# Rows stored unscaled with their statistics, weight splitting on VectorE, and a second token group of seven tiles

## The chip, the cores and the metric

The kernel runs on one core of a Trainium2 chip (trn2). The metric is the device time of one execution in microseconds (us). A core has TensorE (matrix products, PE), VectorE (DVE), ScalarE (ACT), GpSimd (POOL) and SyncE (SP). Each runs its own instruction stream in order; they meet only at semaphores. SyncE issues most of the transfers, ScalarE the stores of expert results, GpSimd every indirect (gather and scatter) transfer.

## The reference

6250 nodes (padded to 49 tiles of 128) with 256 features go through a graph step and then a mixture of 8 experts, of which each node uses two. Only edges 0 to 6249 matter, one for each node.

```python
# graph step, on h = layernorm(x)
xt = (h @ weight).reshape(-1, 4, 64)
alpha = softmax(leaky_relu(xt[src]·attn_l + xt[dst]·attn_r, 0.01), over the 4 heads)
x = x + repeat(sum over heads of alpha[n] * xt[dst[n]], 4 times)
# experts, on g = layernorm(x)
probs = softmax(g @ gate_w + gate_b); top 2 of 8, with their probabilities as weights
x = x + sum over the two experts of prob * (gelu(g @ W1 + b1) @ W2 + b2)
```

## The kernel before

**Table stage.** TensorE turns each 128-row tile of x and multiplies it by `wcat` (256 x 308: the projection with the mean already taken out, the attention scores, the gate logits). ScalarE copies the product out of PSUM and, in the same instruction, scales each row by 1/std of its own row (`a_scale`), so that `transformed_rows` in HBM (the table) holds finished rows. The 1/std comes from VectorE: `seven(g)` takes the statistics of seven tiles (`bn_stats`), 11 small dependent instructions of a reciprocal root (`rstd`), and then raises `a_rstd`, on which ScalarE waits at the first of each seven tiles. `product_out` writes into one of three chunk buffers (4 tiles, 3 tiles, 4, 3, ...); GpSimd's `copy_chunk` takes the scores and logits out of the chunk into `alxg`, SyncE stores the chunk in the table, and the fourth chunk after it may then reuse the buffer. The small array `src_scores` (four numbers for each row) is stored once for every seven tiles.

The items that TensorE and ScalarE work through in this stage are listed in `ITEMS`: 14 of them are the gathered rows of the first seven tiles (group 0, which does not wait for the table, and takes x itself through indirect transfers), 49 are tiles for the table. Item numbers from 17 on are tile number + 14.

**Weights.** Each expert's W1 and W2 are split in a high part (ScalarE, `split_high`, between items) and a low part (GpSimd, `split_low`, one expert after each of the first 8 chunk copies), each a 128 x 1024 instruction.

**Groups.** The nodes are routed in groups of tiles, `SIZES`. A group needs its gathered table rows, then on VectorE a chain: scores, softmax over heads (exponential on ScalarE), weighting (L995), sums (L1001, L1005), addition to x (L1013), on ScalarE the squares (L667), a reciprocal root, logits, the best two experts, on TensorE the ranks, and then positions (`posi`, L1081), from which GpSimd scatters the normalised rows into `dispatched_rows` ordered by expert. `full_tiles` then tells which 128-row tiles of an expert are complete (`ti`). Group 0 goes through this chain inside the table stage. GpSimd's program in between is: `copy_chunk(0)` to `(8)`, the 14 scatters of group 0, `copy_chunk(9)` to `(13)`, wait for all stores, then for each group g: gathers up to and including group g+1, scatters of group g.

**Expert stage.** 105 tiles j run through a software pipeline. In iteration j TensorE does `turn_x(j+1)`, the second product of tile j-2, `turn_h(j-1)` and the first product of tile j+1; ScalarE `x_high(j+1)`, `gelu(j)`, `h_high(j-1)`; VectorE `x_low(j+1)` (L1139) and `h_low(j-1)` (L1144). `READY` says after which group which tiles can be loaded: here tiles 0 to 6 after group 0, 7 to 14 after group 1, 15 to 20 after group 2. The chains of groups 1 to 9 are cut in pieces and put between these by `PLAN`: for each group the iteration at which it starts, and for VectorE and ScalarE a list with one pair for each iteration: so many pieces ahead of `h_low` (on ScalarE ahead of `gelu`), so many behind it. The last group must be complete (positions, 8 padding stores `pads` on SyncE) before tile 57 can be loaded.

**End.** The two expert results of each node are gathered, weighted and added, and the result is stored.

The change touches `SIZES`, `FULL`, `PLAN` and its tables (L31 to L44), `seven` (L832), `stats` (L826), `split_low` (L550), `copy_chunk` (L557), `gathers` (L563), `product_out` (L637), `group` (L942) and the order of calls at L1113 to L1135, SyncE's order from L338 to L406 and ScalarE's item list at L691 to L708.

## Time and profile before

| | |
|---|---|
| median of 3 runs | 700.23 us (698.8 to 701.14) |
| the profiled execution | 701.63 us, of which the span of the trace is 699.9 us |
| mean granted TensorE clock | 0.894 of full speed |
| busy share of the span | TensorE 77%, VectorE 55%, ScalarE 45%, GpSimd 49% |
| table stage, to the first gather from the table | 0 to 161 us, TensorE busy 101 us |
| chain that ended last | TensorE 46%, VectorE 15%, no visible wait 12%, ScalarE 9%, DMA 7%, GpSimd 5% |

The busy shares are means over stages with different limits. The chain of work that ended last passes through every engine, so the question is at each place which engine was waited for. A timeline row gives start, duration, engine, source line, operation, tile and count, and in square brackets the idle time before it and what released it.

### The profile page before, as it was taken

How to read it: one execution, taken by the hardware profiler on the slowest of the kernel's cores; microseconds unless marked ns; L12 is line 12 of the kernel's file. 1: busy time of each engine (PE TensorE's matmuls, PEld its weight loads, DVE VectorE, ACT ScalarE, POOL GpSimd, SP SyncE). 2: the span in 40 equal slices, each digit the busy share in tenths (PEclk: the TensorE clock that was granted, in tenths of full speed). 3: DMA queues.
4: the chain of work that ended last, by engine and by line, in shares of the span. 5: the costliest groups of instructions: out<-in, count | busy, mean ns of one | idle time of the engine just before them, and what ended most of it. 6: DMA issues, size and time to landing. Idle time of an engine off the chain costs nothing.

```text
span 699.9 us, 13557 instructions
## 1 busy us (share of the span) xinstructions
...
## 2 busy tenths in 40 slices
...
GB/s 258 229 87 329 149 214 77 204 159 122 49 61 190 122 255 77 135 165 132 158 125 187 156 92 210 125 98 137 60 76 76 104 206 244 283 266 272 258 250 116
DMA packets 90730, 114.00 MB, mean 163 GB/s; under 512 B 19973, under 2 KB 78253, under 8 KB 90529
## 3 DMA queue, kind: packets, MB, share of 16 engines
...
q14 instruction: 41, 0.33, 0.2%
...
## 4 chain that ended last, share of the span: by engine, by line
PE 46%; DVE 15%; issue 12%; ACT 9%; DMA 7%; POOL 5%; ACTq 2%; SPq 2%; DVEq 0%; POOLq 0%
PE bank L1337 6%; PE bank L1343 5%; PE bank L1338 5%; PE bank L1230 5%; PE bank L1326 5%; PE bank L1312 5%; PE bank L1313 4%; PE bank L1317 4%; PE bank L1192 4%; ACT bank L667 3%; DVE hTlo L1144 3%; ACT hThi L735 2%; PE bank L1314 2%; POOL dispatched_rows L581 2%; DMA xr<-x,edge 2%
## 5 line engine op out<-in xcount | busy, mean ns | idle before, releaser
L581 POOL DMA_INDIRECT dispatched_rows<-gx,posi x98 | 98.6, 1006 | 132.0 <-DVE posi L1081 85.7
L595 POOL DMA_INDIRECT gx<-expert_rows,posi x98 | 102.8, 1049 | 106.5 <-DMA expert_rows<-yb 80.3
L1337 PE MATMUL bank<-w2hi,hThi 128*128 x420 | 119.5, 316 | 24.9 <-ACT hThi L735 22.0
L1338 PE MATMUL bank<-w2lo,hThi 128*128 x420 | 110.9, 293 | 0.0
L1144 DVE TENSOR_TENSOR hTlo<-bank,hThi 128x512 fp32r<-128x512 f32 x105 | 72.0, 686 | 69.3 <-ACT hThi L735 69.1
L1337 PEld LDWEIGHTS bank<-w2hi,hThi 128*128 128x128 f32 x420 | 83.2, 198 | 31.8 <-issue 31.5
L1230 PE MATMUL bank<-wcat,turned 128*128 128x308 f32 (+2 forms) x252 | 83.1, 457 | 24.4 <-ACT turned L635 24.4
L717 ACT ACTIVATE xThi<-bank 128x256 fp32r<-128x256 f32 x105 | 40.0, 381 | 127.1 <-PE bank L1192 125.8
L1312 PE MATMUL bank<-w1hi,xThi 128*128 x210 | 95.6, 455 | 2.0 <-ACT xThi L717 2.0
L1139 DVE TENSOR_TENSOR xTlo<-bank,xThi 128x256 fp32r<-128x256 f32 x105 | 44.1, 420 | 89.1 <-ACT xThi L717 88.8
L723 ACT ACTIVATE hb<-bank 128x512 f32<-128x512 f32 x105 | 62.6, 596 | 64.3 <-issue 60.3
L1313 PE MATMUL bank<-w1lo,xThi 128*128 x210 | 85.9, 409 | 0.0
L1338 PEld LDWEIGHTS bank<-w2lo,hThi 128*128 128x128 f32 x420 | 83.8, 199 | 0.1
L735 ACT ACTIVATE hThi<-bank 128x512 fp32r<-128x512 f32 x105 | 62.7, 597 | 27.5 <-PE bank L1326 22.2
L1230 PEld LDWEIGHTS bank<-wcat,turned 128*128 128x128 f32 x252 | 48.3, 219 | 37.7 <-ACT turned L635 27.3
L1343 PE MATMUL bank<-w2hi,hTlo 128*128 x420 | 70.8, 293 | 0.9 <-DVE hTlo L1144 0.8
L1317 PE MATMUL bank<-w1hi,xTlo 128*128 x210 | 68.1, 406 | 4.1 <-DVE xTlo L1139 3.8
L1326 PE MATMUL bank<-ident,hb 128*128 128x128 f32 x420 | 66.7, 284 | 0.0
L1192 PE MATMUL bank<-ident,xin 128*128 128x128 f32 x210 | 41.8, 282 | 31.0 <-DMA xin<-dispatched_rows 31.0
L1164 DVE TENSOR_TENSOR yb<-bank,b2bc 128x256 f32<-128x256 f32 x60 | 25.5, 425 | 71.7 <-PE bank L1343 38.4
L1343 PEld LDWEIGHTS bank<-w2hi,hTlo 128*128 128x128 f32 x420 | 60.7, 199 | 1.8 <-DVE hTlo L1144 1.7
L1192 PEld LDWEIGHTS bank<-ident,xin 128*128 128x128 f32 x210 | 29.6, 143 | 46.4 <-DMA xin<-dispatched_rows 21.5
...
## 6 DMA issues: line engine op xcount, KB each, us to landing
xin<-dispatched_rows SPq DMA_DIRECT2D x105, 128.0 KB
expert_rows<-yb ACTq DMA_DIRECT2D x105, 128.0 KB
...
transformed_rows<-xt SPq DMA_DIRECT2D x7, 592.0 KB, 3.8
...
```

What stands on the lines that cost most here:

```text
L581: pool.indirect_dma_start(xs, bass.IndirectOffsetOnAxis(posi[:, k, i:i + 1], 0), gx[:, SLOT[k], 0:D], None, bounds_check=XS_ROWS - 1, oob_ ...
L595: pool.indirect_dma_start(gx[:, c + i * GT, 0:D].bitcast(I32), None, ys, bass.IndirectOffsetOnAxis(posi[:, k, i:i + 1], 0), bounds_check=X ...
L1144: dve.tensor_tensor(hTlo[:, :], bank[3 + j % 2][:, :], hThi[:, :].bitcast(F32), ALU.subtract).then_inc(p_hlo, 1)
L1192: ins = pe.transpose(to[:, c * P:(c + 1) * P], src[:, c * P:(c + 1) * P], ident[:, :])
L1230: ins = pe.matmul(row_bank(i)[:, 0:b - a], turned[:, i % RING, c * P:(c + 1) * P], wcat[:, c, a:b], start=c == 0, stop=c == KC - 1)
L1312: pe.matmul(o, lhs, weights(w1hi, at, c * HID, HID), start=c == 0, stop=False)
L1313: pe.matmul(o, lhs, weights(w1lo, at, c * HID, HID), start=False, stop=False)
L1317: ins = pe.matmul(o, xTlo[:, c * P:(c + 1) * P], weights(w1hi, at, c * HID, HID), start=False, stop=c == KC - 1)
L1326: ins = pe.transpose(bank[3 + j % 2][:, c * P:(c + 1) * P], hb[:, j % 2, c * P:(c + 1) * P], ident[:, :])
L1337: pe.matmul(o, lhs, weights(w2hi, at, c * D, D), start=c == 0, stop=False)
L1338: pe.matmul(o, lhs, weights(w2lo, at, c * D, D), start=False, stop=False)
L1343: ins = pe.matmul(o, hTlo[:, c * P:(c + 1) * P], weights(w2hi, at, c * D, D), start=False, stop=c == HC - 1)
```

## The change

In words:

- The table rows stay unscaled (`product_out` is a plain copy, 309 columns wide: the new last column of `wcat` gives the row mean). Six numbers of `bn_stats` stand ahead of each table row (302 instead of 296 numbers), and the node's own record (scores, logits, mean, six statistics: 19 numbers) replaces the four numbers in `src_scores`. `seven` is gone; `own_stats` runs only `bn_stats`, and `copy_chunk` copies these six numbers into the chunk, after waiting for them (`a_own`).
- In exchange every group, not only group 0, begins with the reciprocal root of its gathered statistics (two new pieces at the head of `group`).
- `split_low` moves from GpSimd to VectorE. Four experts' weights are loaded and split earlier.
- SyncE stores a chunk after `copy_chunk`, not beside it. Group 0's scatters stand after `copy_chunk(6)`, not `(8)`.
- Groups 1 and 2 (4 and 3 tiles) become one group of seven: nine groups. The later groups start one or two iterations earlier (34 instead of 36, 47 instead of 49) and have other cuts.

```diff
-SIZES = (7, 4, 3, 7, 7, 4, 3, 7, 4, 3)
-FULL = (0, 1, 2, 3, 4, 5)
+SIZES = (7, 7, 7, 7, 4, 3, 7, 4, 3)
+FULL = (0, 1, 2, 3, 4)
...
-PLAN = {1: (3, SECOND), 2: (5, THIRD), 3: (8, SEVEN), 4: (16, SEVEN), 5: (24, FOUR), 6: (30, THREE), 7: (36, SEVEN),
-        8: (43, FOUR), 9: (49, THREE)}
+SEVEN = (((2, 1), (0, 3), (3, 3), (2, 0), (0, 2), (3, 3), (0, 2), (1, 0)),
+PLAN = {1: (3, SECOND), 2: (8, SEVEN), 3: (15, SEVEN), 4: (22, FOUR), 5: (28, THREE), 6: (34, SEVEN), 7: (41, FOUR),
+        8: (47, THREE)}
...
+    SS = 6
+    RW = SS + TW
+    OWN_W = H + E + 1 + SS
+    SLOT_W = RW + OWN_W
```

```diff
             load_expert(0)
+            sp.dma_start(xa[:, 0, :, :], seven_rows(x, 0)).then_inc(a_in[0], 16)
+            load_expert(1)
             sp.dma_start(xa[:, 1, :, :], seven_rows(x, 1)).then_inc(a_in[1], 16)
             sp.dma_start(gateb[:, :], gate_b.partition_broadcast(P)).then_inc(s_gb, 16)
-            load_expert(1)
...
+            load_expert(4)
+            load_expert(5)
...
                     sp.wait_ge(a_turn, PLACE[GT * (seven + 1) - 1, 2] + 1)
-                    sp.wait_ge(a_rstd, seven + 1)
+                    sp.wait_ge(a_own, GT * (seven + 1))
                     sp.dma_start(xa[:, seven % 2, :, :], seven_rows(x, seven + 2)).then_inc(a_in[seven % 2], 16)
-                sp.wait_ge(a_out, PLACE[k1 - 1, 2] + 1)
+                sp.wait_ge(a_cp, c + 1)
                 sp.dma_start(seven_rows(table, seven)[:, k0 % GT:k0 % GT + k1 - k0, :],
-                             xt[:, c % CHUNKS, 0:k1 - k0, 0:TW]).then_inc(a_store[c % CHUNKS], 16)
+                             xt[:, c % CHUNKS, 0:k1 - k0, 0:RW]).then_inc(a_store[c % CHUNKS], 16)
                 if half:
-                    sp.wait_ge(a_cp, c + 1)
-                    sp.dma_start(seven_rows(src_scores, seven), alxg[:, seven * GT:(seven + 1) * GT, 0:H]
+                    sp.dma_start(seven_rows(src_scores, seven), own[:, seven * GT:(seven + 1) * GT, :]
                                  ).then_inc(a_alstore, 16)
-                if c + 4 < E:
-                    load_expert(c + 4)
+                if c + 6 < E:
+                    load_expert(c + 6)
+                if c == 4:
+                    store_x2(0)
```

```diff
-            def split_low(e):
-                at = slice(e * WIDTH, (e + 1) * WIDTH)
-                for i, (hi, lo) in enumerate(((w1hi, w1lo), (w2hi, w2lo))):
-                    pool.wait_ge(s_whi, 2 * e + 1 + i)
-                    pool.tensor_tensor(lo[:, at], lo[:, at].bitcast(F32), hi[:, at].bitcast(F32), ALU.subtract
-                                       ).then_inc(s_wlo, 1)
...
 
             def copy_chunk(c):
 
-                k0 = ENDS[c] - (GT - CUT if c % 2 else CUT)
+                k0, m = ENDS[c] - (GT - CUT if c % 2 else CUT), GT - CUT if c % 2 else CUT
                 pool.wait_ge(a_out, PLACE[ENDS[c] - 1, 2] + 1)
-                pool.tensor_copy(alxg[:, k0:ENDS[c], :], xt[:, c % CHUNKS, 0:ENDS[c] - k0, TW:AW]).then_inc(a_cp, 1)
+                pool.tensor_copy(own[:, k0:ENDS[c], 0:H + E + 1], xt[:, c % CHUNKS, 0:m, RW:SS + AW + 1])
+                pool.wait_ge(a_own, ENDS[c])
+                pool.tensor_copy(xt[:, c % CHUNKS, 0:m, 0:SS], own[:, k0:ENDS[c], H + E + 1:OWN_W]).then_inc(a_cp, 1)
 
...
                 gather_first(k)
             for c in range(2 * SEVENS):
                 copy_chunk(c)
-                if c < E:
-                    split_low(c)
-                if c == 8:
+                if c == 6:
                     scatters(0)
             for i in range(CHUNKS):
```

```diff
                 else:
-                    seven, c = k // GT, CHUNK[k]
-                    if k % GT == 0:
-                        act.wait_ge(a_rstd, seven + 1)
+                    c = CHUNK[k]
                     if c >= CHUNKS and k % GT in (0, CUT):
                         act.wait_ge(a_store[c % CHUNKS], 16 * (c // CHUNKS))
-                        act.wait_ge(a_cp, c - CHUNKS + 1)
-                    act.activation(chunk_tile(k), row_bank(i)[:, 0:AW], ACT.Copy,
-                                   scale=a_scale[:, seven % 2, k % GT:k % GT + 1]).then_inc(a_out, 1)
+                    act.activation(chunk_tile(k)[:, SS:SS + AW + 1], row_bank(i)[:, 0:AW + 1], ACT.Copy
+                                   ).then_inc(a_out, 1)
...
+                if i in (6, 9, 12, 15, 26, 30):
+                    split_high({6: 2, 9: 3, 12: 4, 15: 5, 26: 6, 30: 7}[i])
+                if i == 22:
                     run(rest, 1)
-                if i in (29, 31, 33, 34, 35, 36, 37):
+                if i in (33, 34, 35, 36, 37, 38, 39):
                     run(rest, 1)
-                if i in (40, 41, 42, 43, 44, 45, 46):
+                if i in (41, 42, 43, 44, 45, 46, 47):
                     run(rest, 1)
             product_out(len(ITEMS) - 1)
```

```diff
+            def split_low(e):
+                at = slice(e * WIDTH, (e + 1) * WIDTH)
+                for i, (hi, lo) in enumerate(((w1hi, w1lo), (w2hi, w2lo))):
+                    dve.wait_ge(s_whi, 2 * e + 1 + i)
+                    dve.tensor_tensor(lo[:, at], lo[:, at].bitcast(F32), hi[:, at].bitcast(F32), ALU.subtract
+                                      ).then_inc(s_wlo, 1)
...
-            def seven(g):
-                s = g % 2
-                if g:
-                    dve.wait_ge(a_in[s], 16 * (g // 2 + 1))
-                    for i in range(GT):
-                        ins = dve.bn_stats(st[:, i, :], xa[:, s, i, :])
-                    t.did(ins)
-                t.wait()
...
-                t.wait()
-                if g >= 2:
-                    dve.wait_ge(a_out, PLACE[GT * (g - 1) - 1, 2] + 1)
-                rstd(ve, a_scale[:, s, :])
-                t.did(dve.tensor_tensor(std[:, g * GT:(g + 1) * GT], ve, a_scale[:, s, :], ALU.mult))
-                dve.sem_inc(a_rstd, 1)
+                dve.bn_stats(gx[:, SLOT[k], 0:SS], gathered(k, 0))
+                dve.bn_stats(gx[:, SLOT[k], SLOT_W - SS:SLOT_W], gathered(k, 1)).then_inc(a_stat, 1)
+
+            def own_stats(k0, k1):
+                for k in range(k0, k1):
+                    if k % GT == 0:
+                        dve.wait_ge(a_in[k // GT % 2], 16 * (k // GT // 2 + 1))
+                    dve.bn_stats(own[:, k, H + E + 1:OWN_W], xa[:, k // GT % 2, k % GT, :]).then_inc(a_own, 1)
+
 
...
+                msum, md, vs, md2, vs2, ve = (ln[k][:, 0:2 * m].rearrange("p (t a) -> p t a", a=2)
+                                              for k in (0, 1, 2, 4, 8, 5))
+
+                def s(i):
+                    return gx[:, b0:b0 + m, i:SLOT_W - SS + i + 1:SLOT_W - SS]
+
...
-                    t.did(dve.tensor_tensor(sc[:, N, :], gx[:, b0:b0 + m, MW:TW], gx[:, b0:b0 + m, TW:GW], ALU.add))
+                dve.tensor_tensor(vs, s(2), s(5), ALU.add)
+                t.did(dve.tensor_tensor(md, s(1), s(4), ALU.subtract))
+                t.wait()
+                t.did(dve.tensor_tensor(md2, md, md, ALU.mult))
+                t.did(dve.tensor_scalar(vs2, vs, 1.0 / D, EPS, ALU.mult, ALU.add))
+                t.wait()
+                t.did(dve.scalar_tensor_tensor(ve, md2, 0.25, vs2, ALU.mult, ALU.add))
+                t.wait()
+                yield
+                rstd(ln[5][:, 0:2 * m], rst[:, N, :].rearrange("p t a -> p (t a)"))
+                yield
+                if g == 0:
+                    dve.wait_ge(a_out, PLACE[FIRST - 1, 1] + 1)
+                t.did(dve.tensor_tensor(sc2[:, N, :, :],
+                                        gx[:, b0:b0 + m, RW - H:RW + H].rearrange("p t (a h) -> p t a h", a=2),
+                                        rst[:, N, :].unsqueeze(3).to_broadcast([P, m, 2, H]), ALU.mult))
+                t.wait()
```

```diff
             stats(1)
             stats(2)
+            own_stats(0, 2)
+            split_low(1)
             stats(3)
-            seven(1)
+            own_stats(2, 7)
+            split_low(2)
             stats(4)
             dve.wait_ge(s_bhi, 1)
             half = slice(P // 2, P)
             dve.tensor_tensor(br[half, :], btmp[half, :], br[half, :].bitcast(F32), ALU.subtract).then_inc(s_blo, 1)
             stats(5)
+            split_low(3)
+            own_stats(7, 14)
+            split_low(4)
             stats(6)
+            split_low(5)
             dve.wait_ge(s_gb, 16)
-            dve.wait_ge(s_const, 25)
-            run(rest, 14)
-            seven(2)
-            seven(3)
-            run(rest, 8)
-            seven(4)
+            dve.wait_ge(s_const, 26)
             run(rest, 3)
-            seven(5)
-            seven(6)
+            own_stats(14, 16)
+            run(rest, 11)
+            own_stats(16, 21)
+            split_low(6)
+            own_stats(21, 25)
+            split_low(7)
+            run(rest, 4)
+            own_stats(25, 28)
+            run(rest, 4)
+            own_stats(28, 32)
+            run(rest, 3)
+            own_stats(32, NT)
```

Three places show how instructions move.

VectorE in the table stage, around the end of the scores of group 0 (`he`), before:

```order
L976 TENSOR_REDUCE hm<-sc 128x7 [waits s_steps]
L978 TENSOR_TENSOR he<-sc,hm 128x28 [waits s_steps]
L982 TENSOR_REDUCE hsum<-he 128x7 [waits s_hexp]
L984 RECIPROCAL hrec<-hsum 128x7 [waits s_steps]
L987 TENSOR_TENSOR hrec<-hrec,rst 128x7 [waits s_steps]
L989 TENSOR_TENSOR alpha<-he,hrec 128x28 [waits s_steps]
L995 TENSOR_TENSOR gx<-gx,alpha 128x2x292 [waits s_steps]
```

and now, where `own` is the tensor with the nodes' own records and `xa` holds the tiles of x:

```order
L956 TENSOR_REDUCE hm<-sc 128x7 [waits s_steps]
L958 TENSOR_TENSOR he<-sc,hm 128x28 [waits s_steps]
L831 BN_STATS own<-xa 128x6 [waits a_in0]
L831 BN_STATS own<-xa 128x6
L962 TENSOR_REDUCE hsum<-he 128x7 [waits s_hexp]
L964 RECIPROCAL hrec<-hsum 128x7 [waits s_steps]
L966 TENSOR_TENSOR hrec<-hrec,rst 128x7 [waits s_steps]
L968 TENSOR_TENSOR alpha<-he,hrec 128x28 [waits s_steps]
L974 TENSOR_TENSOR gx<-gx,alpha 128x2x292 [waits s_steps]
```

Statistics of two tiles of `xa`, which wait for a transfer of x (`a_in0`), now stand between the scores and the softmax sums of group 0.

GpSimd up to the first scatters (`dispatched_rows<-gx,posi`), before:

```order
L554 TENSOR_TENSOR w1lo<-w1lo,w1hi 128x1024 [waits s_whi]
L554 TENSOR_TENSOR w2lo<-w2lo,w2hi 128x1024 [waits s_whi]
L561 COPY alxg<-xt 128x36 [waits a_out]
L554 TENSOR_TENSOR w1lo<-w1lo,w1hi 128x1024 [waits s_whi]
L554 TENSOR_TENSOR w2lo<-w2lo,w2hi 128x1024 [waits s_whi]
L561 COPY alxg<-xt 128x48 [waits a_out]
L581 DMA dispatched_rows<-gx,posi 52096x256 [waits s_nr,s_pos]
```

and now:

```order
L558 COPY own<-xt 128x3x13 [waits a_out]
L560 COPY xt<-own 128x3x6 [waits a_own]
L558 COPY own<-xt 128x4x13 [waits a_out]
L560 COPY xt<-own 128x4x6 [waits a_own]
L580 DMA dispatched_rows<-gx,posi 52096x256 [waits s_nr,s_pos]
```

The low parts are gone, each chunk has a second copy that waits for `a_own`, and the scatters stand one pair of chunks earlier (the copies of chunk 7 follow them).

VectorE at iteration 4 of the expert stage, where group 1 starts behind an `x_low` and ahead of an `h_low` (`hTlo`), before:

```order
L1139 TENSOR_TENSOR xTlo<-bank,xThi 128x256 [waits p_xhi]
L972 TENSOR_TENSOR sc<-gx 128x16 [waits s_gath9,s_gath10,s_gath8,s_gath7]
L974 SCALAR_TENSOR_TENSOR sc<-sc 128x16 [waits s_steps]
L976 TENSOR_REDUCE hm<-sc 128x4 [waits s_steps]
L978 TENSOR_TENSOR he<-sc,hm 128x16 [waits s_steps]
L1144 TENSOR_TENSOR hTlo<-bank,hThi 128x512 [waits p_hhi]
L982 TENSOR_REDUCE hsum<-he 128x4 [waits s_hexp]
L984 RECIPROCAL hrec<-hsum 128x4 [waits s_steps]
L989 TENSOR_TENSOR alpha<-he,hrec 128x16 [waits s_steps]
```

and now, the last rows up to the same `hTlo` (15 rows of the statistics and of the root stand ahead of them):

```order
L811 SCALAR_TENSOR_TENSOR rst<-ln 128x14 [waits s_steps]
L948 TENSOR_TENSOR sc<-gx,rst 128x56 [waits s_steps]
L952 TENSOR_TENSOR sc<-sc 128x28 [waits s_steps]
L954 SCALAR_TENSOR_TENSOR sc<-sc 128x28 [waits s_steps]
L956 TENSOR_REDUCE hm<-sc 128x7 [waits s_steps]
L958 TENSOR_TENSOR he<-sc,hm 128x28 [waits s_steps]
L1132 TENSOR_TENSOR hTlo<-bank,hThi 128x512 [waits p_hhi]
L962 TENSOR_REDUCE hsum<-he 128x7 [waits s_hexp]
L964 RECIPROCAL hrec<-hsum 128x7 [waits s_steps]
L966 TENSOR_TENSOR hrec<-hrec,rst 128x7 [waits s_steps]
L968 TENSOR_TENSOR alpha<-he,hrec 128x28 [waits s_steps]
```

Sixteen instructions and one more (`hrec`) join the chain, the operations cover seven tiles instead of four, and the second chain (of three tiles) that followed it is gone.

## Rows read from the trace of the kernel before

**Rows 1.** Windows by stage: busy us (count) of PE, PEld, DVE, ACT, POOL; clock, DMA.

```profile
161.00:239.00 78.00, 43.53 (x228) 35.98 (x229) 35.37 (x173) 30.28 (x63) 40.71 (x42) 0.73 0.33 105
239.00:498.00 259.00, 216.61 (x1342) 186.08 (x1340) 147.91 (x612) 142.93 (x314) 126.78 (x127) 0.92 0.44 143
498.00:671.00 173.00, 172.29 (x1165) 156.05 (x1164) 98.95 (x216) 73.46 (x140) 88.09 (x84) 1.00 0.64 192
```

**Rows 2.** Timeline of TensorE, table stage: start us, us, what, idle before and releaser.

```profile
58.66 0.44 PE L1192 MATMUL bank<-ident,xa 128*128 128x128 f32 x2 [2.54 <-DMA xa<-x]
...
78.72 2.42 PE L1230 MATMUL bank<-wcat,turned 128*128 128x308 f32 x4 [12.92 <-ACT turned L635]
...
104.22 0.20 PE L1257 MATMUL bank<-both,upper 128*128 128x56 bf16 x1 [6.67 <-DVE both L1063]
...
117.57 0.48 PE L1272 MATMUL bank<-ident,eqt 128*128 128x128 f32 x1 [6.16 <-DVE ti L913]
```

**Rows 3.** Timeline of ScalarE, end of the table stage.

```profile
141.75 0.52 ACT L651 ACTIVATE xt<-bank,a_scale 128x308 f32<-128x308 f32 x1 [6.04 <-POOL alxg L561]
```

**Rows 4.** Windows, a free-running stretch of the table stage.

```profile
125.00:135.00 10.00, 10.00 (x50) 7.41 (x49) 4.55 (x22) 6.26 (x17) 7.85 (x8) 1.00 0.78 258
```

**Rows 5.** Timeline of VectorE, routing of the first group, and an addition of a later one.

```profile
51.60 6.86 DVE L995 TENSOR_TENSOR gx<-gx,alpha 128x584 f32<-128x584 f32 x3
...
93.14 1.64 DVE L1026 TENSOR_SCALAR veps<-sq 128x7 f32<-128x7 f32 x1 [10.09 <-ACT bank L667]
...
114.65 0.18 DVE L1081 CAST posi<-posf 128x14 int32<-128x14 f32 x1
...
244.33 2.42 DVE L995 TENSOR_TENSOR gx<-gx,alpha 128x584 f32<-128x584 f32 x3
```

**Rows 6.** Timeline of GpSimd.

```profile
46.87 2.34 POOL L554 TENSOR_TENSOR w1lo<-w1lo,w1hi 128x1024 fp32r<-128x1024 f32 x1
...
123.65 1.03 POOL L581 DMA_INDIRECT dispatched_rows<-gx,posi  x1 [0.65 <-issue]
...
161.05 1.01 POOL L569 DMA_INDIRECT gx<-transformed_rows,edge  x1 [8.74 <-DMA src_scores<-alxg]
...
212.70 0.98 POOL L581 DMA_INDIRECT dispatched_rows<-gx,posi  x1 [0.30 <-issue]
...
244.54 1.38 POOL L569 DMA_INDIRECT gx<-transformed_rows,edge  x1 [0.30 <-issue]
```

**Rows 7.** DMA issues, section 6 and the DMA view: KB each, median us to landing.

```profile
transformed_rows<-xt SPq DMA_DIRECT2D x7, 592.0 KB, 3.8
...
src_scores<-alxg SPq DMA_DIRECT2D x7, 14.0 KB, 7.8
```

**Rows 8.** Timeline of VectorE, expert stage.

```profile
182.82 0.17 DVE L972 TENSOR_TENSOR sc<-gx 128x16 f32<-128x16 f32 x1
...
202.50 0.17 DVE L1081 CAST posi<-posf 128x8 int32<-128x8 f32 x1
...
238.57 0.69 DVE L1144 TENSOR_TENSOR hTlo<-bank,hThi 128x512 fp32r<-128x512 f32 x1 [2.75 <-ACT hThi L735]
```

**Rows 9.** Timeline of TensorE, tile 7 of the experts.

```profile
218.16 0.69 PE L1192 MATMUL bank<-ident,xin 128*128 128x128 f32 x2 [12.22 <-DMA xin<-dispatched_rows]
```

**Rows 10.** Timeline of VectorE, the reciprocal-root chain of the first group.

```profile
35.55 0.18 DVE L952 TENSOR_TENSOR ln<-gst 128x14 f32<-128x14 f32 x1
...
38.45 0.17 DVE L823 SCALAR_TENSOR_TENSOR rst<-ln 128x14 f32<-128x14 f32 x1
```

**Rows 11.** Timeline of ScalarE, expert stage.

```profile
251.94 0.48 ACT L667 ACTIVATE bank<-gx,nmean 128x256 f32<-128x256 f32 x1 [3.44 <-DVEq L1018]
...
281.32 1.28 ACT L657 ACT_TABLE_LOAD   x1
```

**Rows 12.** Timelines of VectorE and SyncE, the last group's positions and tile 57.

```profile
472.80 0.17 DVE L1078 TENSOR_TENSOR posi<-posf,far 128x6 int32<-128x6 f32 x1
...
485.22 13.97 SPq L426 DMA_DIRECT2D xin<-dispatched_rows  x6
```

135 lines of the change are left out of this document (42 added, 93 removed).

## The prediction

> **What bounds the kernel now.** I read the windows by stage first. From 498 to 671 us TensorE is busy without a break at full clock: 1165 matrix instructions, 25 for a tile, so 46.6 tiles at 3.7 us [rows 1]. From 239 to 498 it does about 50 tiles (1342, 26 for a tile) in 259 us; at 3.8 us (one product more) they would take 190, so some 70 us are waits. From 161 to 239 it is busy for 43.5 of 78 us. The change can gain in the waits only; the stage from 498 on and the end (29 us of gathering results) stay.
>
> Then the timelines say who is waited for. In the table stage TensorE waits 2.5 us for a transfer of x, 12.9 us for ScalarE, 6.7 and 6.2 us for VectorE's routing of group 0 [rows 2]. The 12.9 us are `a_rstd`: ScalarE's copy of tile 14 needs the third `seven`, which VectorE has queued behind group 0's softmax. Near the end ScalarE itself waits 6.0 us for a chunk copy on GpSimd, queued behind 14 scatters [rows 3]. Unhindered, this stage runs 50 instructions in 10 us, 6 for a tile: 1.2 us each [rows 4].
>
> **The table stage, part by part.** VectorE first. It loses seven chains of 3.7 us with their waits and gets 16 subtractions of 1024 elements. The nearest row is L995 of a later group, 2.42 us for 7 x 292 = 2044 elements without GpSimd's arithmetic beside it, so 1.2 us each, 19 us together; in the table stage the same L995 took 6.86 us [rows 5], with GpSimd's 2.3 us subtractions beside it [rows 6]. Before, the weighting, sums and message of group 0 lost about 17 us in this way; now GpSimd has only copies of 0.2 us there. Six of the eight pairs stand ahead of group 0's scores, which I put at 49.5 us instead of 45.8. That costs nothing: behind them stand the statistics of tiles 14 and 15, and the transfer of x they need lands at about 59 us (TensorE's wait for it ends at 58.66 [rows 2]; the same loads are ahead of it). Then 0.7 us of statistics and 7.3 us of softmax, weighting, sums and addition: message and mean at 67.
>
> ScalarE's seven squares stand at items 33 to 39. TensorE restarts at 59, its first items at half clock take twice as long, one weight split (2 us) falls in between, so item 33 comes at about 69; with a square an item takes 1.4 us: done at 78 instead of 93 (rows 5 has VectorE's wait for it ending at 93.14). From there to `posi` before: 21.5 us, in which stood one whole `seven` (5.4 us) and some 7 us of waits for GpSimd's subtractions; now 9.3 us, with five short `bn_stats` runs hidden or counted. So `posi` at 87.4 instead of 114.65, 27 us earlier.
>
> GpSimd's scatters then follow at 88.3, not at 123.65, where they were held by chunk 8 [rows 6]. Fourteen take 18.2 us (step 1.3), so they end at 106.5, and only then chunk 7 is copied. This is a new wait: ScalarE cannot write tile 35 until chunk 7 has been stored. It arrives at about 97 and gets it at 106.5 + 0.5 + 3.8 (landing of a chunk store [rows 7]) = 111. Before, it waited until 141.75 but for tile 42. So 30.7 us earlier with seven tiles more to do, 7 x 1.25 = 8.8: gain 21.9. Queued behind ScalarE's wait are all the later table copies; nothing else.
>
> Last, the gathers started 8.7 us after the last copy, for the store of `src_scores` [rows 6], whose 14 KB take 7.8 us at the median, more than a chunk of 592 KB [rows 7]: it is cut in 896 runs of 16 bytes. Now it is 128 runs of 532 bytes. I take the 3.8 us of a chunk, plus 0.7 for its issue: gain 4.2 (bounds 0 and 6). Table stage: -26 us, bounds -15 (the scatters find their rows late) and -32.
>
> The wider gathers (302 and 19 numbers) I cost at nothing, since issuing sets their step; bounds 0 and 0.4 us for each. The row at 244.54 has 1.38 us, where GpSimd's indirect instructions otherwise take 0.98, and L995 with two inputs in SBUF runs at that moment [rows 5, 6]. The Trainium skill (SBUF — State Buffer, Who interferes with whom) says that such a `tensor_tensor` should not hold back the writing of descriptors, which it marks as inferred. This trace does not agree; by the page the moved subtractions would cost the first gathers nothing, by the row 8 x 0.4 = 3 us at most, beside a transfer wait.
>
> **The start of the experts.** Tile 7 needs all of group 1, now seven tiles. Before: chain from 182.8 to `posi` at 202.5, eight scatters, transfer, TensorE at 218.16 [rows 8, 9]. The new head costs 35.55 to 38.6, 3.1 us [rows 10], and 0.5 for two small operations. ScalarE has its exponential behind `he`, and the Gelu behind that, so this shift reaches `h_low` in full. Three tiles more widen the weighting by 3/7 of 2.42 = 1.0, the sums and message by about 0.8, the addition by 0.8, squares by 1.9 (0.64 each [rows 11]), the search by 0.7 and small ones by 0.1: +8.9. Six more scatters: 6 x 1.3 = 7.7. TensorE restarts 16.6 us later, relative to the end of the table stage. But then the chain of the three-tile group, which stood between 218 and 239, is gone: before, tile 7's `h_low` came 20.4 us after the restart (238.57 [rows 8]); now two slow and one full iteration bring it after 13.4. Net +9.6; bounds 4 (nothing of the head's cost shows) and 15.
>
> **The later groups.** Seven on either side, of 7, 7, 4, 3, 7, 4, 3 tiles. Each gets 3.1 us on VectorE between `x_low` and `h_low`. An iteration has 3.8 - 1.1 us free there and `h_low` may start some 3.2 us after `x_low` ends, so VectorE's delay is just covered. ScalarE's is not: it waits for `he` 1.75 us longer before its exponential, and TensorE then for `h_high`. In the seven-tile groups this is paid back: four squares ahead of the Gelu, where ScalarE waited 3.4 us [rows 11], now stand behind `h_high`; I put these groups at +0.3 each. In the four- and three-tile groups the squares now wait for an addition that comes after `h_low` instead of ahead of it, another 1.3: +3 each. Sum: 3 x 0.3 + 4 x 3 = +13; bounds 0 (all covered) and 7 x 5.2 = 36 (head, scores and exponential all shown).
>
> The exponential and the Gelu change ScalarE's table twice in a group, 1.28 us each [rows 11], and the exponential follows the load at once. The Trainium skill (ScalarE: Activation LUTs, What ACT_TABLE_LOAD costs) puts a switch at about 2.66 us with its drain; this trace shows no drain. One group less saves two loads, which lie inside the start counted above; by the page they would be 5.3 us in place of 2.6.
>
> The last group is planned two iterations earlier. Before, its positions were there at 472.8 and tile 57 was loaded at 485.2 [rows 12], with TensorE idle for about 9 us. Two tiles more lie behind it now: 2 x 3.8 = -7.6 (bounds 0, -10).
>
> **Sum.** -26 + 9.6 + 13 - 7.6 = -11, on the profiled execution's 701.6 us: 690.6. The median of the runs shown is 1.4 lower: 689.
>
> **The rivals.** (A) More is gained: the pieces of the later groups disappear in slack, as the idle time of VectorE suggests (148 of 259 us busy [rows 1]): -26 + 9.6 + 0 - 9 = -25, 675 us. Against it: ScalarE works in order and already delays TensorE once in each group. (B) The gain of the table stage halves, because one of the many in-order waits on VectorE (x, high parts, ScalarE's progress) is hit late: `posi` at 100, -13 in place of -26: 702, about the same as before. For it: six weight pairs and their loads crowd the first 45 us. (C) Slower: the head of each later group shows in full. Place: `h_low` and the exponential in iteration 0 of each group. Price: 5.2 x 7 = 36, which gives -26 + 9.6 + 36 - 7.6 = +12: 712 us. It turns the result from (26 - 9.6 + 7.6) / 7 = 3.4 us for each group on. (D) The change doesn't do what it says: VectorE's subtractions meet GpSimd's gathers, and scatters of group 0 stay where they were, held by the copies' wait for `a_own`. Then only the 4 us of the small store remain, against +15: 711 us. Against it: the statistics up to tile 24 stand ahead of the squares' result.
>
> **Chances.** Forecast (681 to 697) 0.58, A 0.18, B 0.12, C 0.08, D 0.04. About 0.3% (2 us) is what a measurement of this kernel can tell from no change. Faster: 0.58 + 0.18 + a third of B + a little = 0.81; same 0.08; slower 0.11. Range 672 to 702: it takes in A and B, leaves out C and D and the ends of the forecast's bounds.
>
> **What would show it.** In the changed trace: no wait of 12 us for ScalarE at tile 14; group 0's `posi` near 87; ScalarE waiting 13 us for a chunk store at tile 35; the first gather from the table near 135, within 5 us of the last copy; tile 7 turned near 208; `h_low` of tiles 8 to 56 in about 265 us (259 before); no wait above 4 us at tile 57. It is wrong if `posi` comes after 100, if VectorE's subtractions take over 2 us, or if later groups cost over 3.4 us more each.

## The result, and the profile after

The changed kernel takes 703.96 us (median of 20 runs, 699.18 to 707.87) beside 699.47 us for the kernel before in the same session (20 runs, 694.96 to 704.01). The ratio is 1.005, 95% interval 1.0029 to 1.0071: slower by half a per cent. The forecast was 689 us, with a range of 672 to 702. The profiled execution took 704.31 us, the span of its trace is 702.5 us, and its mean granted clock is 0.906 (0.894 before).

The stages, first, in the columns of [rows 1]:

```profile
161.00:239.00 78.00, 34.38 (x195) 29.16 (x195) 33.70 (x146) 25.41 (x55) 38.39 (x39) 0.69 0.33 100
239.00:498.00 259.00, 204.02 (x1259) 171.13 (x1258) 159.28 (x699) 134.36 (x299) 112.06 (x112) 0.95 0.42 137
498.00:671.00 173.00, 173.00 (x1172) 156.77 (x1171) 98.04 (x214) 74.06 (x141) 85.12 (x83) 1.00 0.64 191
```

Between 239 and 498 us TensorE did 1259 matrix instructions, 83 fewer than before in the same time, while VectorE did 87 more. That window is where the loss is; behind 498 us both kernels run without a break.

The start of `h_low`, VectorE's subtraction behind the hidden layer, is the clock of the argument, as it stands once in each tile's iteration. Its times in us:

| `h_low` of tile | before | after | after minus before |
|---|---|---|---|
| 0 | 173.15 | 151.30 | -21.9 |
| 7 | 238.57 | 228.44 | -10.1 |
| 8 | 243.72 | 234.04 | -9.7 |
| 49 before, 47 after (last group's first) | 454.98 | 457.44 | +2.5 |
| 57 | 500.98 | 504.62 | +3.6 |
| 104 | 674.02 | 677.34 | +3.3 |

So the table stage gave 21.9 us, the start of the experts took 11.7 back, and tiles 8 to 57 took another 13.3.

How far one trace can be trusted here is seen in three of the experiments below (the exponential later, the heads without roots, the squares split), which leave the table stage as it is: `h_low` of tile 0 starts at 151.3 us in the changed kernel and at 155.5, 154.7 and 151.7 in them. Differences of up to 4 us in this stage say nothing by themselves.

The table stage. TensorE's timeline, which answers to [rows 2] (start us, us, what, idle time before it and its releaser):

```profile
62.05 0.67 PE L1180 MATMUL bank<-ident,xa 128*128 128x128 f32 x2 [2.82 <-DMA xa<-x]
...
89.41 0.21 PE L1246 MATMUL bank<-both,upper 128*128 128x56 bf16 x1 [6.12 <-DVE both L1039]
...
116.99 2.43 PE L1218 MATMUL bank<-wcat,turned 128*128 128x309 f32 x4 [11.09 <-ACT turned L632]
```

The wait of 12.92 us for `a_rstd` is gone. In its place, as forecast, stands a wait of 11.09 us, for ScalarE, which itself waits for the store of a chunk (its timeline, answering to [rows 3]):

```profile
116.23 0.43 ACT L645 ACTIVATE xt<-bank 128x309 f32<-128x309 f32 x1 [12.34 <-DMA transformed_rows<-xt]
```

VectorE, answering to [rows 5]: the weighting, a subtraction of low parts, the end of the wait for the squares, the positions of group 0.

```profile
63.56 2.42 DVE L974 TENSOR_TENSOR gx<-gx,alpha 128x584 f32<-128x584 f32 x3
...
73.49 1.22 DVE L818 TENSOR_TENSOR w2lo<-w2lo,w2hi 128x1024 fp32r<-128x1024 f32 x1
...
83.01 0.17 DVE L1002 TENSOR_SCALAR veps<-sq 128x7 f32<-128x7 f32 x1 [4.72 <-ACT bank L661]
...
91.62 0.17 DVE L1057 CAST posi<-posf 128x14 int32<-128x14 f32 x1
```

GpSimd, answering to [rows 6]: first chunk copy, first and last scatter of group 0, first gather from the table, and a gather beside VectorE's weighting of group 1.

```profile
49.65 0.23 POOL L558 COPY own<-xt 128x52 f32<-128x52 f32 x1 [18.62 <-ACT xt L645]
...
94.43 1.03 POOL L580 DMA_INDIRECT dispatched_rows<-gx,posi  x1 [11.50 <-ACT gx L668]
...
111.25 0.99 POOL L580 DMA_INDIRECT dispatched_rows<-gx,posi  x1 [0.30 <-issue]
...
139.41 1.01 POOL L568 DMA_INDIRECT gx<-transformed_rows,edge  x1 [5.21 <-DMA src_scores<-own]
...
170.78 1.51 POOL L571 DMA_INDIRECT gx<-src_scores,edge  x1 [0.30 <-issue]
```

The three `gx` weightings of L974 take 2.42 us in place of 6.86, a subtraction 1.22 us, the positions are there at 91.62 in place of 114.65, and the first gather starts 21.6 us earlier. Tile 7, answering to [rows 9]:

```profile
213.23 0.69 PE L1180 MATMUL bank<-ident,xin 128*128 128x128 f32 x2 [19.86 <-DMA xin<-dispatched_rows]
```

The later groups. The waits between 239 and 498 us (engine, tile and line, releaser: us in total, times, longest), of the kernel before:

```profile
PE bank L1337 <- ACT hThi L735: 20.2, 18, 4.1
...
ACT bank L667 <- DVEq L1018: 12.3, 7, 3.5
...
ACT he L657 <- DVE he L978: 1.0, 1, 1.0
PE bank L1343 <- DVE hTlo L1144: 0.8, 2, 0.6
PE bank L1312 <- ACT xThi L717: 0.8, 2, 0.4
```

and of the changed one:

```profile
PE bank L1326 <- ACT hThi L729: 24.0, 17, 3.5
...
ACT bank L661 <- DVEq L998: 18.1, 7, 3.7
...
ACT he L651 <- DVE he L958: 15.0, 6, 3.2
...
PE bank L1301 <- ACT xThi L711: 13.1, 12, 2.8
...
PE bank L1332 <- DVE hTlo L1132: 6.1, 8, 1.5
```

`ACT bank` here are the squares, which wait for VectorE's addition (DVEq is VectorE's sequencer). ScalarE's exponential waited once for 1.0 us, now six times for 15.0 us; TensorE's waits rose from 0.8 to 13.1 us for `x_high` (`xThi`), from 20.2 to 24.0 for `h_high` (`hThi`) and from 0.8 to 6.1 for `h_low` (`hTlo`).

VectorE's order in the first iteration of a later group has changed with its length. Before, the scores' last step (`he`) stood ahead of `h_low`:

```profile
280.14 0.19 DVE L978 TENSOR_TENSOR he<-sc,hm 128x28 f32<-128x28 f32 x1
281.33 0.69 DVE L1144 TENSOR_TENSOR hTlo<-bank,hThi 128x512 fp32r<-128x512 f32 x1 [1.00 <-ACT hThi L735]
```

Now the statistics and the root stand ahead of `h_low` and `he` stands behind it (the first pair of VectorE's tuple is (2, 1) in place of (1, 0)), here in the group that starts at iteration 15:

```profile
268.78 0.69 DVE L1132 TENSOR_TENSOR hTlo<-bank,hThi 128x512 fp32r<-128x512 f32 x1
...
270.35 0.19 DVE L958 TENSOR_TENSOR he<-sc,hm 128x28 f32<-128x28 f32 x1
```

`h_high` was done at 266.3, so `h_low` starts 2.5 us late, and `he` follows 1.6 us behind its start. What this does to the other engines is seen in the groups that start at iterations 15 and 22, in ScalarE's timeline

```profile
270.57 0.23 ACT L651 ACTIVATE he<-he 128x28 f32<-128x28 f32 x1 [3.00 <-DVE he L958]
...
322.81 0.48 ACT L661 ACTIVATE bank<-gx,nmean 128x256 f32<-128x256 f32 x1 [3.65 <-DVEq L998]
...
325.21 0.36 ACT L711 ACTIVATE xThi<-bank 128x256 fp32r<-128x256 f32 x1
```

and TensorE's:

```profile
269.52 0.75 PE L1332 MATMUL bank<-w2hi,hTlo 128*128 x4 [0.98 <-DVE hTlo L1132]
...
325.71 0.79 PE L1301 MATMUL bank<-w1hi,xThi 128*128 x1 [2.79 <-ACT xThi L711]
```

TensorE waits 0.98 us for `h_low` (269.52). The exponential (270.57) has waited 3.00 us for `he`; the `x_high` queued behind it starts at 270.70, and TensorE gets its operand at 271.20. Behind that stand the table load for the Gelu, the Gelu and `h_high` (273.82), for which TensorE waits another 1.36 us. In the four-tile group the squares wait 3.65 us for VectorE's addition, the four of them end at 325.3, and `x_high`, queued behind, starts at 325.21: TensorE has waited 2.79 us for it.

### The profile page after: what moved, and what is told of

Its sections match the earlier page's. It is cut to its first block, busy times and chain, and to the rows that moved or that the text cites. A ratio compares the mean times of both kernels' runs of the same rounds, so it can differ in the third digit from the quotient of the medians.

```text
span 702.5 us, 13492 instructions
## 1 busy us (share of the span) xinstructions
PE 532.4 (76%) x3176; PEld 448.2 (64%) x3176; DVE 372.9 (53%) x1298; ACT 310.6 (44%) x681; POOL 306.2 (44%) x352
## 4 chain that ended last, share of the span: by engine, by line
PE 43%; DVE 20%; issue 11%; ACT 9%; DMA 7%; POOL 5%; ACTq 2%; SPq 1%; DVEq 1%; POOLq 0%
PE bank L1218 6%; PE bank L1326 5%; PE bank L1301 4%; PE bank L1332 4%; PE bank L1327 4%; POOL dispatched_rows L580 4%; PE bank L1302 4%; PE bank L1315 4%; PE bank L1306 4%; PE bank L1180 4%; DVE hTlo L1132 3%; ACT bank L661 3%; ACT hThi L729 2%; PE bank L1303 2%; DMA xr<-x,edge 2%
## 5 line engine op out<-in xcount | busy, mean ns | idle before, releaser
L594 POOL DMA_INDIRECT gx<-expert_rows,posi x98 | 100.2, 1023 | 105.9 <-DMA expert_rows<-yb 78.2
L1326 PE MATMUL bank<-w2hi,hThi 128*128 x420 | 118.0, 312 | 33.0 <-ACT hThi L729 30.7
L1218 PE MATMUL bank<-wcat,turned 128*128 128x309 f32 (+2 forms) x252 | 80.7, 445 | 16.0 <-ACT turned L632 16.0
L1315 PE MATMUL bank<-ident,hb 128*128 128x128 f32 x420 | 65.1, 279 | 0.0
L1180 PEld LDWEIGHTS bank<-ident,xin 128*128 128x128 f32 x210 | 29.6, 142 | 43.7 <-DMA xin<-dispatched_rows 20.2
```

Source lines behind the costliest of these rows:

```text
L594: pool.indirect_dma_start(gx[:, c + i * GT, 0:D].bitcast(I32), None, ys, bass.IndirectOffsetOnAxis(posi[:, k, i:i + 1], 0), bounds_check=X ...
L1180: ins = pe.transpose(to[:, c * P:(c + 1) * P], src[:, c * P:(c + 1) * P], ident[:, :])
L1218: ins = pe.matmul(row_bank(i)[:, 0:b - a], turned[:, i % RING, c * P:(c + 1) * P], wcat[:, c, a:b], start=c == 0, stop=c == KC - 1)
L1315: ins = pe.transpose(bank[3 + j % 2][:, c * P:(c + 1) * P], hb[:, j % 2, c * P:(c + 1) * P], ident[:, :])
L1326: pe.matmul(o, lhs, weights(w2hi, at, c * D, D), start=c == 0, stop=False)
```

## The experiments

All of them but one are edits of the changed kernel. Ratios are to the kernel before, timed in the same session; the changed kernel has 1.005.

**The exponential one iteration later.** The second tuple of a plan is ScalarE's: for each iteration, how many pieces of the group's work stand ahead of the Gelu and behind `h_high`.

```diff
-SEVEN: ((0, 1), (0, 0), (0, 0), (0, 4), (3, 0), (3, 4))
+SEVEN: ((0, 0), (0, 1), (0, 0), (0, 4), (3, 0), (3, 4))
-FOUR:  ((0, 1), (0, 0), (0, 4), (0, 0), (4, 0))
+FOUR:  ((0, 0), (0, 1), (0, 4), (0, 0), (4, 0))
-THREE: ((0, 1), (0, 0), (0, 3), (0, 0), (3, 0))
+THREE: ((0, 0), (0, 1), (0, 3), (0, 0), (3, 0))
```

> The changed kernel with ScalarE's exponential of each later group placed one iteration later, behind `h_high` of iteration 1 in place of iteration 0; all else is the same. Theory S (ScalarE, which works in order, waits for VectorE's longer head, and TensorE then for `x_high`, `h_low` and `h_high`): the waits of the exponential for `he` (6 waits, 15.0 us between 239 and 498 us) fall under 3 us, TensorE gets back about 2 us in each of 7 groups, so the kernel takes 14 us less than the changed one, ratio to the kernel before 0.985. Rival Q (only the squares that wait for the addition, and the shorter cycle of 7 iterations, cost time): the exponential's wait goes, but TensorE's waits stay within 4 us, ratio 1.000 to 1.005.

Measured: 688.19 us, ratio 0.9804 (0.9756 to 0.9853), about 17 us less than the changed kernel, somewhat more than theory S asked for; Q falls. The exponential of a group is no longer among the waits; ScalarE's timeline shows it right behind the load of its function table:

```profile
272.43 1.28 ACT L651 ACT_TABLE_LOAD   x1
...
273.73 0.23 ACT L651 ACTIVATE he<-he 128x28 f32<-128x28 f32 x1
```

Of the other waits in the same window, TensorE's for `h_high` fell most, from 24.0 to 13.7 us; those of the squares (18.1 before the edit) and of `x_high` (13.1) fell little:

```profile
ACT bank L661 <- DVEq L998: 14.3, 7, 2.7
PE bank L1326 <- ACT hThi L729: 13.7, 14, 2.2
...
PE bank L1301 <- ACT xThi L711: 10.9, 7, 2.8
```

So the exponential's wait reached TensorE mainly through `h_high`; most of the waits for `x_high` belong to the squares.

**The heads without their roots.**

```diff
                 yield
-                rstd(ln[5][:, 0:2 * m], rst[:, N, :].rearrange("p t a -> p (t a)"))
+                if g < 2:
+                  rstd(ln[5][:, 0:2 * m], rst[:, N, :].rearrange("p t a -> p (t a)"))
                 yield
```

> The changed kernel without the twelve instructions of the reciprocal roots (2.5 us on VectorE) in the heads of groups 2 to 8, which take the roots of group 1 instead; this part of the computation is left out. Theory H (the head's length sets the price): the exponential comes 2.5 us earlier in each of 7 groups, its wait is gone, and TensorE gets back about 2 us a group: 14 us less than the changed kernel, ratio 0.985. Rival Q (the squares' places and the shorter cycle): 0 to 4 us less, ratio 1.000 to 1.005.

Measured: 691.67 us, ratio 0.9851 (0.9808 to 0.9893), as theory H said. ScalarE's wait for `he`, 15.0 us in the changed kernel, is down to

```profile
ACT he L651 <- DVE he L959: 3.2, 6, 0.7
```

Twelve small instructions on VectorE, some 17 us in all over seven groups, are worth 2% here because `h_low` and ScalarE stand behind them (TensorE's waits for `h_low` fall from 6.1 to 2.4 us too), and one iteration more of distance is worth as much. No run puts `he` ahead of `h_low` again with the roots in place, so what the order by itself costs is not known; with the roots out, the exponential's wait is 0.5 us a group.

**The ten groups of before.**

```diff
-SIZES = (7, 7, 7, 7, 4, 3, 7, 4, 3)
-FULL = (0, 1, 2, 3, 4)
+SIZES = (7, 4, 3, 7, 7, 4, 3, 7, 4, 3)
+FULL = (0, 1, 2, 3, 4, 5)
...
-SECOND = (((0, 0), (3, 7), (0, 15)), ((0, 0), (1, 0), (0, 14)), 2, 2, 1)
+SECOND = (((0, 0), (3, 7), (0, 15)), ((0, 0), (1, 0), (0, 8)), 2, 2, 1)
...
-PLAN = {1: (3, SECOND), 2: (8, SEVEN), 3: (15, SEVEN), 4: (22, FOUR), 5: (28, THREE), 6: (34, SEVEN), 7: (41, FOUR),
-        8: (47, THREE)}
+THIRD = (((0, 13), (4, 4), (2, 2)), ((0, 1), (3, 0), (3, 0)), 2, 2, 2)
+PLAN = {1: (3, SECOND), 2: (5, THIRD), 3: (8, SEVEN), 4: (16, SEVEN), 5: (24, FOUR), 6: (30, THREE), 7: (36, SEVEN),
+        8: (43, FOUR), 9: (49, THREE)}
...
```

> The changed kernel with the ten groups of before (7, 4, 3, 7, 7, 4, 3, 7, 4, 3 tiles) and the iterations at which they start there (3, 5, 8, 16, 24, 30, 36, 43, 49); the cuts of a later group stay as in the changed kernel. Theory H (the longer head of each group costs the 3.3 us a group by itself): the table stage keeps its 22 us, the start loses some 4 us in place of 11.5, the later groups lose 20 us as in the changed kernel, the last group's wait of 7 us for its tile is back: -22 + 4 + 20 = +2, ratio 1.003. Rival R (what costs is that a seven-tile group has 7 iterations in place of 8): the later groups lose 5 us or less, -22 + 4 + 5 = -13, ratio 0.981.

Measured: 705.22 us, ratio 1.0058 (1.0025 to 1.0092): theory H, and R falls. From the first gather to `h_low` of tile 7 it takes 80.7 us, 3.2 more than before (4 expected), and from `h_low` of tile 8 to that of tile 57 277.1 us in place of 257.3: +19.8, with the same iterations for each group as before. TensorE's timeline has the wait for the last group's tile again:

```profile
490.43 0.69 PE L1182 MATMUL bank<-ident,xin 128*128 128x128 f32 x2 [6.59 <-DMA xin<-dispatched_rows]
```

**The squares of the small groups split.**

```diff
-FOUR:  ((0, 1), (0, 0), (0, 4), (0, 0), (4, 0))
+FOUR:  ((0, 1), (0, 0), (0, 0), (2, 2), (4, 0))
-THREE: ((0, 1), (0, 0), (0, 3), (0, 0), (3, 0))
+THREE: ((0, 1), (0, 0), (0, 0), (2, 1), (3, 0))
```

> The changed kernel with the squares of the four- and three-tile groups split over iteration 3 (two ahead of the Gelu, the rest behind `h_high`) in place of all behind `h_high` in iteration 2, where ScalarE waits up to 3.65 us for the addition on VectorE; the exponential stays where the change has it. Theory: TensorE's four waits for `x_high` behind them (2.8, 1.9, 2.8 and 1.9 us) go and some 0.5 us a group comes back ahead of the Gelu: 7 us less than the changed kernel, ratio to the kernel before 0.995. Rival: the wait only moves to the Gelu and the third iteration: ratio 1.003 to 1.006.

Measured: 698.72 us, ratio 0.9978 (0.9953 to 1.0003), a little less gain than the 0.995 expected, which the interval just misses; it excludes the rival too. TensorE's waits for `x_high` fell from 13.6 to 4.3 us (between 225 and 498 us), and its waits for `h_high` rose from 25.3 to 29.4.

**The low parts back on GpSimd.**

```diff
             for c in range(2 * SEVENS):
                 copy_chunk(c)
+                if c < E:
+                    split_low(c)
                 if c == 6:
                     scatters(0)
```

(with the eight calls on VectorE taken out)

> The changed kernel with the 16 subtractions of the low parts back on GpSimd, a pair behind each of the first eight chunk copies; all else is the same. Theory (the two engines hold each other up): VectorE's weighting, sums and message of group 0 take some 17 us more in place of the 7 us that they take in the changed kernel, the positions come near 105 us in place of 91.6, the scatters behind them keep ScalarE waiting for its chunk until about 130, and the first gather comes near 153 in place of 139 to 142: 13 us more than the changed kernel, ratio 1.023. Rival (the gain of the table stage came from the removed chains and waits alone): the first gather comes before 144, ratio 1.000 to 1.008.

Measured: 713.65 us, ratio 1.0187 (1.0149 to 1.0225); the direction and the mechanism are right, the size is smaller. VectorE's weighting, two sums (L989), message (L993) and positions:

```profile
64.22 2.43 DVE L983 TENSOR_TENSOR gx<-gx,alpha 128x584 f32<-128x584 f32 x3
...
66.68 3.48 DVE L989 TENSOR_TENSOR gx<-gx 128x438 f32<-128x438 f32 x2
...
70.20 2.73 DVE L993 TENSOR_TENSOR msg<-gx 128x511 f32<-128x511 f32 x1
...
98.95 0.17 DVE L1066 CAST posi<-posf 128x14 int32<-128x14 f32 x1
```

and GpSimd's subtractions around them, and the first gather:

```profile
61.60 2.34 POOL L558 TENSOR_TENSOR w2lo<-w2lo,w2hi 128x1024 fp32r<-128x1024 f32 x1
...
66.82 2.72 POOL L558 TENSOR_TENSOR w1lo<-w1lo,w1hi 128x1024 fp32r<-128x1024 f32 x1
...
149.62 1.01 POOL L575 DMA_INDIRECT gx<-transformed_rows,edge  x1 [5.31 <-DMA src_scores<-own]
```

While no subtraction runs on GpSimd (63.9 to 66.8), the weighting takes its 2.43 us; from 66.82 on the sums take 3.48 in place of 1.29 us and the message 2.73 in place of 0.72. That is 4.2 us in all, not 17, since GpSimd happened to wait for ScalarE during the weighting. The positions come 7.3 us later and the first gather 10.2 us later than in the changed kernel's trace; against the other traces with that table stage (first gather at 139.9, 142.0 and 142.3) it is 7 to 10 us. The medians say 9.6 us.

**The scatters spread over the copies.**

```diff
             for c in range(2 * SEVENS):
                 copy_chunk(c)
-                if c == 6:
-                    scatters(0)
+                if 7 <= c <= 12:
+                    scatters(0, 0 if c == 7 else c - 6, c - 5)
```

> The changed kernel with group 0's 14 scatters on GpSimd spread over the chunk copies: four behind copy 7, two behind each of copies 8 to 12, in place of all 14 behind copy 6; all else is the same. Theory: the 12.3 us that ScalarE waits at 116.2 us for a chunk store are the price of 18 us of scatters in one piece in front of the copy of chunk 7. They go, the first gather from the table starts near 129 in place of 139.4 us, and what follows moves with it: 10 us less than the changed kernel, ratio to the kernel before 0.990. Rival: the third load of x, VectorE's statistics, or the first tile's load take the place of the wait, and the first gather comes after 136: ratio 1.000 to 1.005.

Measured: 689.68 us, ratio 0.983 (0.9781 to 0.9878), 15 us less than the changed kernel, where 10 were expected. ScalarE's wait for a chunk store is gone, and the first gather from the table starts at

```profile
126.36 1.01 POOL L568 DMA_INDIRECT gx<-transformed_rows,edge  x1 [5.96 <-DMA src_scores<-own]
```

**The same edit in the kernel before.**

```diff
-                if c == 8:
-                    scatters(0)
+                if 8 <= c <= 13:
+                    scatters(0, 0 if c == 8 else c - 7, c - 6)
```

> The kernel before with group 0's 14 scatters spread over the chunk copies (two behind each of copies 8 to 13, two more behind copy 8) in place of all behind copy 8; nothing of the change is in it. It says what the same edit is worth there, so what the change is worth beside it. Theory: ScalarE's wait of 6.0 us for the copy at 141.75 goes and nothing else moves: 5 us less than the kernel before, ratio 0.993. Rival: the scatters behind the last copies push the first gather from the table out, ratio 0.998 to 1.005.

Measured: 701.96 us, ratio 0.9998 (0.9964 to 1.0033): the rival's number. The profiled execution took 707.0 us, the longest of its twelve, so its trace is no more than a hint, and it is not the rival's way: the first gather does not move (160.72 us, 161.05 before), ScalarE still waits 3.6 us at a chunk store, and the first expert tile is turned at 165.3 in place of 162.2. There the edit is worth nothing. That it is the change's earlier positions (91.6 us) that leave the room for it is likely, but not shown.

**Three edits together** (exponential later, squares split, scatters spread).

```diff
-SEVEN: ((0, 1), (0, 0), (0, 0), (0, 4), (3, 0), (3, 4))
+SEVEN: ((0, 0), (0, 1), (0, 0), (0, 4), (3, 0), (3, 4))
-FOUR:  ((0, 1), (0, 0), (0, 4), (0, 0), (4, 0))
+FOUR:  ((0, 0), (0, 1), (0, 0), (2, 2), (4, 0))
-THREE: ((0, 1), (0, 0), (0, 3), (0, 0), (3, 0))
+THREE: ((0, 0), (0, 1), (0, 0), (2, 1), (3, 0))
```

with the scatters as above.

> The changed kernel with three edits together: the exponential one iteration later, the squares of the four- and three-tile groups split over iteration 3, the scatters of group 0 spread over the chunk copies. The first and the third gave -2.4% and -2.2% of the changed kernel's time by themselves. If their places are separate, as the traces say (one behind 239 us, one ahead of 140 us), they add up: 704 - 17 - 15 - 5 = 667 us, ratio to the kernel before 0.954. If VectorE or the second group's gathers take over: ratio above 0.970.

Measured: 667.42 us, ratio 0.9543 (0.9502 to 0.9585), as added up: 4.6% faster than the kernel before. The squares' part of it is not shown: the median has room for their 5 us, but from `h_low` of tile 8 to tile 57 it takes 253.0 us here and 253.1 with the exponential's edit alone (in an execution of 672.0 us, 4.6 above the median), and no run has the other two edits without them.

**Spread more.**

```diff
-SEVEN: ((0, 0), (0, 1), (0, 0), (0, 4), (3, 0), (3, 4))
+SEVEN: ((0, 0), (0, 1), (0, 0), (0, 3), (2, 2), (1, 4), (2, 0))
-FOUR:  ((0, 0), (0, 1), (0, 0), (2, 2), (4, 0))
+FOUR:  ((0, 0), (0, 1), (0, 0), (2, 2), (1, 3))
-THREE: ((0, 0), (0, 1), (0, 0), (2, 1), (3, 0))
+THREE: ((0, 0), (0, 1), (0, 0), (2, 1), (0, 3))
```

> The three edits, and in the seven-tile groups the squares as 3, 2 and 2 over iterations 3 and 4 in place of 4 and 3, the normalizations as 1, 4 and 2 over iterations 5 and 6 in place of 3 and 4, and those of the smaller groups mostly behind `h_high`. Theory: TensorE's remaining waits for `h_high` of 1.2 to 2.2 us ahead of which three or four such operations stand fall under 1 us: 3 to 5 us less than with the three edits alone, ratio to the kernel before near 0.948. Rival: ScalarE's work per iteration is the same and only changes places: no difference.

Measured: 667.45 us, ratio 0.9528 (0.9492 to 0.9565). The intervals of this and the last overlap almost wholly, so no difference is shown. In the traces TensorE's waits for `h_high` fell from 20.4 to 16.5 us (between 225 and 498 us) and tiles 8 to 57 took 249.2 in place of 253.0, but the execution with which this is compared was 4.6 us above its median.

**Three edits and ten groups.** The sizes and places of "the ten groups of before", with the other tuples of "three edits together":

```diff
-SIZES = (7, 7, 7, 7, 4, 3, 7, 4, 3)
+SIZES = (7, 4, 3, 7, 7, 4, 3, 7, 4, 3)
```

> The three edits of the fastest variant but one, on the changed kernel with the ten groups of before in place of the nine. Theory: regrouping gave nothing by itself (1.0058 against 1.005), as its 8 us at the start were paid for by the last group's wait of 6.6 us, and this stays so with the edits: ratio 0.952 to 0.960. Rival (once the group's waits are short, the denser plan of nine groups pays, or its late tile 7 costs): more than 0.008 away from the nine groups' 0.954.

Measured: 675.25 us, ratio 0.9622 (0.9578 to 0.9666), outside what the theory gave, 0.008 above the nine groups', just at the line drawn and with intervals that touch. So nine groups are probably worth some 5 us once the waits of the groups are short; that is not settled.

## Why the prediction was wrong

It said -26 + 9.6 + 13 - 7.6 = -11. By the clock of `h_low` the trace says:

| term | forecast | measured | from |
|---|---|---|---|
| table stage | -26 | -21.9 | `h_low` of tile 0 |
| start of the experts | +9.6 | +11.7 | tile 0 to 7 |
| later groups | +13 | +20.9 | tiles 8 to the last group's first +12.1, plus 2 iterations fewer at 3.7 us = +19.5; last group -6.2 + 7.6 = +1.4 |
| last group's wait | -7.6 | -7.6 | its wait at tile 57 is gone; taken as forecast (the wait was 6.7 us, read as about 9; with -6.7 here the later groups are +20.0) |
| sum | -11 | +3.1 | h_low of tile 104: +3.3 |

**The failed step is "the later groups".** Their seven heads cost 20.9 us, not 13, and this is 7.9 of the 14 us that the sum missed (the table stage missed 4.1, the start 2.1). Segment by segment, a group's time beyond 3.7 us for each of its tiles, before and after: seven-tile groups 13.1 to 14.5, 14.3 to 15.7 and 11.0 to 12.3 us, so +1.4 each (+0.3 forecast); four- and three-tile groups 9.6 to 13.3, 5.0 to 10.5 and 6.5 to 12.8, so +5.2 on the mean (+3 forecast); the last one +1.4 (+3 forecast).

Two judgements in it were off. The first is "It waits for `he` 1.75 us longer before its exponential", with VectorE's own delay "just covered". The wait is 2.4 us on the mean of all seven groups (0.1 before), up to 3.2, and it costs more than its length, as `x_high`, a table load and `h_high` queue behind it; and VectorE's delay is not covered, as TensorE waits 6.1 us in eight waits for `h_low`. With the exponential one iteration later the six segments from tile 8 to 47 fall from 79.1 us to 60.6 (59.6 before). Two other traces with the changed kernel's plan have 76.1 and 78.4 there, so the exponential's place costs 2.6 to 3.1 us a group, not 1.75, in groups of every size.

The second is the squares of the small groups, on whose later addition I put 1.3 us. ScalarE waits 2.9 to 3.65 us there, where it waited 0.2 to 0.7, and TensorE up to 2.8 us for the `x_high` behind them. With the exponential moved, the small groups still cost 11.3, 6.3 and 10.0 us, 2.1 more than before on the mean.

The payback in the seven-tile groups is real: ScalarE's wait for the addition fell from 3.4 to 1.5 us, and with the exponential moved these groups cost 12.0, 11.8 and 9.3 us, 1.8 less than before. In the changed kernel it is hidden by what the exponential costs. It also cancels the squares' price, which is why moving one instruction brings the whole stretch back to its time before; the two are read from single traces and known to some half a microsecond a group.

The run without the roots confirms the head's part from the other side (65.2), the one with ten groups that the price does not come from the shorter cycle (+19.8 with the old one).

**The table stage** was right in mechanism. Subtractions of 1.22 us (1.2 forecast), no wait at tile 14, the new wait of ScalarE at a chunk store (until 116.2; forecast 111), the first gather 5.2 us behind the last copy. It is 4 us short, and the trace places this early: I took the third load of x to land at 59 us because "the same loads are ahead of it". It is issued at 52.7 in place of 49.3 us, since chunk 0 is stored at 50.1 in place of 46.6; ahead of its fourth tile ScalarE now has six pairs of high parts, where it had four, 2 us a pair. From there on everything of group 0 is late: TensorE's wait ends at 62.05 (58.66 before), the addition at 70.4 (67 forecast), the positions stand at 91.62 (87.4). This is read from the traces; no run has moved the pairs back, and it can't be all: in the run with the squares split the load happened to be issued 2.1 us earlier (50.5), and the positions came only 0.5 us earlier (91.1). At `h_low` of tile 0 the missing 4 us are no more than what the traces of this stage differ by; at the positions they are more (91.1 to 91.8 in four of them). The scatters then start 2.8 us behind the positions, held by the normalization on ScalarE, where I had 0.9. That the low parts on GpSimd made a third to a half of the gain is shown by the run that puts them back: +7 to +10 us at the first gather.

The wait of ScalarE at the chunk store was priced right and accepted as if it came with the change. It doesn't: with the scatters spread it goes, and 15 us with it.

**The start of the experts** came out nearly by its working: first gather to positions of group 1 +9.0 us (8.9 forecast), tile 7 turned +16.7 (16.6), at 213.23; `h_low` 15.2 us after it (13.4 forecast, 20.4 before). Of these 1.8 us, 1.6 belong to the failed step: group 2 starts in iteration 8, its root stands ahead of `h_low` of tile 7, and `h_low` starts at 228.44 though `h_high` was done at 226.9. The `src_scores` store gave 3.5 us (5.21 in place of 8.74), 4.2 forecast.

**The rivals.** C, "the head of each later group shows in full", named the place, `h_low` and the exponential in iteration 0, and is what happened at more than half its price (3.0 in place of 5.2 us for each group). Its point of decision, 3.4 us a group, leaned on the forecast of the other terms; with the measured ones it is (21.9 - 11.7 + 7.6) / 7 = 2.5, and 3.0 lies beyond it. B's halved gain of the table stage and D's change without effect didn't happen, nor A's free later groups; with the exponential moved they are nearly free in the sum (60.6 against 59.6 us). None of the three signs of being wrong appeared (`posi` at 91.6 with 100 as the limit, subtractions of 1.22 us with 2, 3.0 us a group with 3.4): each was set for one term with the others as forecast, and it took three terms that were each off by less. C had a chance of 0.08, far too little for a step whose price I could bound only from 0 to 36 us.

What the Trainium skill says of SBUF (SBUF — State Buffer, "Who interferes with whom"), that a `tensor_tensor` with two SBUF inputs should not hold back the writing of descriptors, this trace does not bear out either: the gather at 170.78, beside L974, took 1.51 us, where its neighbours take 0.95. The gather also reads its indices (`edge`) from SBUF, and no run here separates whether that reading or the writing of descriptors was held up. Two gathers were longer, by 1 us together.
